# Negated softmax maxima carried by small DMAs into a spare row of two query copies

## The chip, the cores and the metric

The kernel runs on one core of one Trainium2 chip. The metric is the device time of one launch in microseconds (us). TensorE (PE) does the matrix products, VectorE (DVE) and ScalarE (ACT) the elementwise work, GpSimd (POOL) some more of it, and SyncE (SP) issues the loads and stores. PEld is TensorE's load of the stationary operand, which the profile lists apart.

## What is computed

For each of 64 images, with x of 256 tokens by 256 features and a context ctx of 120 tokens by 256, in float32:

```python
x = layernorm(x + attention(queries of x, keys and values of ctx))      # XA, 16 heads of width 16
memory = ctx
h = ln(memory); memory = memory + mha(h, h, bias enc_rel)               # ENC
memory = memory + relu(ln(memory) @ ff1.T + b1) @ ff2.T + b2            # feed-forward A
yn = ln(x); y = x + mha(yn, yn, bias dec_rel_self, causal)              # SA
y = y + mha(ln(y), memory, bias dec_rel_cross)                          # CA
y = y + relu(ln(y) @ ff1.T + b1) @ ff2.T + b2                           # feed-forward B
```

So an image has four attentions (XA, ENC, SA, CA) of 16 heads each. Each is `softmax(q k^T / 4 + bias) v`, and the softmax subtracts the greatest score of each query and head before the exponential.

## The kernel before

**Tiling.** An attention's queries and keys lie with the 256 features on partitions, in two chunks of 128. A chunk holds four groups of 32 rows, and a group holds two heads of 16 rows. The product of scores is made in row groups: four products, each on its own 32 rows of the array, write to four places of PSUM. As a group has two heads, the keys exist twice (`KM[a][:, c, v, :]`), once with the rows of the second head at zero and once with those of the first. ScalarE makes them from the projection with a scale and a bias per partition (`half_mask`, `bk_masked`, L837), so one query tile serves both heads.

**The maximum.** Scores are computed twice. A first time in bfloat16 (`mx`, L666, from `QR` and `KR`, the bfloat16 copies of queries and keys, and on top of the bias that `mb`, L653, writes), with queries on partitions: VectorE takes the maximum over the keys and writes it negated into `NM` (L958). TensorE turns `NM` (`mt`, L725), and ScalarE copies the result to `MT` (L845): in every group of 32 rows, row 2c+p holds the negated maxima of the head p of that group in chunk c.

**The scores.** The second time (`st`) is in float32, with keys on partitions. A unit fills two halves of the tile SC in PSUM. It begins with a product for each head that adds the negated maxima: the stationary operand is one column of the bfloat16 identity, spread over all keys, which picks row 2c+p of `MT` (L686). On top of it the product of keys and queries accumulates (L692). VectorE adds the bias (L969, L976), ScalarE takes the exponential (L811), and `pv` (L737) multiplies with the values. XA has two such units, ENC one, SA three and CA two: eight per image.

**Order.** Each engine has its order written out by hand as a string (`PE_ORDER` and so on). A step such as `st.CA.0/2` is the score unit 0 of CA with lag 2. The loop goes over passes; in pass `it` each step works on image `it` minus its lag. So a pass holds every step once, for different images, and the first and last passes hold only part of the steps. GP is a ring of four banks of PSUM for all products but the scores, SC a pair of double banks for `mb`/`mx` and `st` in turn, so a unit waits until VectorE (in XA's `st` ScalarE) has read the unit before. The weights are loaded anew for each image into a ring of four slots (`w_ring`, L563). SP waits for each slot in its own order, so a load that waits holds back all that stand behind it.

**Set-up.** Before the loop, tables of relative bias are built on VectorE, stored to HBM (`lines`) and read back in Toeplitz form (`tq`, `tk`, in `tables`), the value biases are folded into the output biases by 16 instructions on TensorE (L601), and the feed-forward weights are loaded.

Of the kernel before, what the change touches and what calls it, by code (L numbers as in the profile page):

```python
# [15 lines left out]
P = 128  # L16
# [69 lines left out]
def n_pv(a):  # L86
# [19 lines left out]
    mx.SA.2.0/2 mx.SA.2.1/2 pv.CA.1/3 mx.SA.0.1/2 mx.SA.0.0/2 o.CA/3 ln.D3/3 st.SA.0.0/2 nx.D3/3 st.SA.0.1/2
    f2.A/2 kr.XA/1 st.SA.1.0/2 st.SA.1.1/2 mx.XA.0.0/1 mx.XA.0.1/1 mx.XA.1.0/1 mx.XA.1.1/1 ln.E1/1 st.SA.2.1/2
    st.SA.2.0/2 kr.CA/2 pv.SA.0/2 nx.E1/1 pv.SA.1/2 o.SA/2 ln.D2/2 nx.D2/2 pv.XA.0/1 kr.ENC/1 pv.XA.1/1
    mx.ENC.0.0/1 mx.ENC.0.1/1 o.XA/1 ln.L0/1 st.ENC.0.1/1 nx.L0/1 st.ENC.0.0/1 f2.B.1/3 ln.D1/1 mx.CA.1.0/2
    mx.CA.1.1/2 nx.D1/1 f2.B.0/3 mx.CA.0.0/2 mx.CA.0.1/2 pv.ENC.0/1 st.CA.1.0/2 st.CA.1.1/2 o.ENC/1 kr.SA/1  # L110
# [156 lines left out]
def build(nc, x, ctxt, x_t, ctxt_t, wm, wff1, wff2, cols, rows, rel_up, rel_down, out):  # L267
    with ExitStack() as stack:
# [17 lines left out]
        half_mask = sb("half_mask", [P, 2])  # L286
        bk_masked = sb("bk_masked", [P, 4, KC, 2])
# [21 lines left out]
        QT = {a: sb("QT_" + PRE[a], [P, KC, queries(a)]) for a in range(4)}  # L309
# [5 lines left out]
        MT = {a: sb("MT_" + PRE[a], [P, queries(a)], BF16) for a in range(4)}  # L315
# [56 lines left out]
        loaded = {s[0]: signal(s[0] + "_landed", SP_LAG, [s], 16) for s in SP if s[0] != "w"}  # L372
# [3 lines left out]
        wo_loaded, cols_loaded, ff_loaded = sem("wo_loaded"), sem("cols_loaded"), sem("ff_loaded")  # L376
# [6 lines left out]
        zeroed = sem("zeroed")  # L383
# [136 lines left out]
        def _(sp):  # L520

            for r in range(3):
                sp.dma_start(rel_sb[:, r, 0, :], rel_up[r]).then_inc(toep, 16)
                sp.dma_start(rel_sb[:, r, 1, :], rel_down[r]).then_inc(toep, 16)
# [27 lines left out]
            def body(it):  # L552
                for s, seq in steps(SP, SP_LAG, it):
# [12 lines left out]
                    if s in early and first(seq):  # L566
                        continue
# [573 lines left out]
```

## Time and profile before

| | us |
|---|---|
| median of three runs | 4713.61 |
| lowest, highest | 4711.13, 4717.07 |
| the profiled execution's own time | 4714.77 |
| its span, first to last instruction | 4713.0 |
| PE busy | 4581.8 (97%) |
| DVE busy | 3768.3 (80%) |
| ACT busy | 2539.6 (54%) |
| POOL busy | 912.6 (19%) |
| DMA over the span | 349.60 MB, 74 GB/s |

The page gives the mean TensorE clock of the run as 0.991 of full speed. Busy time of PE is the union of its matmuls with modelled ends, so neighbours overlap a little: for what a group of matmuls costs, the distance from its start to the start of the next is the better reading. The time is that of one launch; its 64 images go through the passes one behind the other.

### The profile page before, as it was taken

How to read it: one execution, taken by the hardware profiler on the slowest of the kernel's cores; microseconds unless marked ns; L12 is line 12 of the kernel's file. 1: busy time of each engine (PE TensorE's matmuls, PEld its weight loads, DVE VectorE, ACT ScalarE, POOL GpSimd, SP SyncE). 2: the span in 40 equal slices, each digit the busy share in tenths (PEclk: the TensorE clock that was granted, in tenths of full speed). 3: DMA queues.
4: the chain of work that ended last, by engine and by line, in shares of the span. 5: the costliest groups of instructions: out<-in, count | busy, mean ns of one | idle time of the engine just before them, and what ended most of it. 6: DMA issues, size and time to landing. Idle time of an engine off the chain costs nothing.

```text
span 4713.0 us, 135283 instructions
## 1 busy us (share of the span) xinstructions
PE 4581.8 (97%) x51280; PEld 3334.9 (71%) x51280; DVE 3768.3 (80%) x6266; ACT 2539.6 (54%) x5057; POOL 912.6 (19%) x1287
## 2 busy tenths in 40 slices
PE   6999999999999999999999999999999999999997
PEld 4677777777777777777777777777777777777775
DVE  5888888888888888788888888887888888888884
ACT  3555555555555555555555555555555555555553
POOL 1121121212111211212121112112121221121120
PEclk8999999999999999999999999999999999999998
DMA  5222222222222222222222222222222222222220
GB/s 180 77 68 75 79 68 73 79 63 75 76 66 79 68 72 79 68 73 79 66 75 75 67 76 71 70 79 68 73 79 68 73 77 67 75 72 69 79 69 23
DMA packets 240079, 349.60 MB, mean 74 GB/s; under 512 B 44800, under 2 KB 108064, under 8 KB 239648
## 3 DMA queue, kind: packets, MB, share of 16 engines
q1 hardware_dynamic: 238688, 342.51, 24.6%
q10 hardware_dynamic: 1344, 6.43, 0.4%
q8 instruction: 33, 0.54, 0.0%
q14 instruction: 14, 0.11, 0.0%
HBM read 331.97 MB, written 16.89 MB: 74 GB/s over the span
## 4 chain that ended last, share of the span: by engine, by line
PE 88%; DVE 6%; issue 4%; DMA 0%; POOL 0%; ACT 0%; DVEq 0%; ACTq 0%; POOLq 0%; SPq 0%
PE GP L626 23%; PE GP L618 15%; PE GP L762 10%; PE GP L737 10%; PE SC L692 9%; PE GP L750 7%; PE SC L666 4%; PE SC L686 4%; PE SC L653 3%; PE GP L611 3%; DVE NM_xa L958 2%; DVE PR L969 1%; DVE OB L987 1%; PE GP L725 1%; DVE OB L992 1%
## 5 line engine op out<-in xcount | busy, mean ns | idle before, releaser
L811 ACT ACTIVATE PR<-PR 128x1024 f32<-128x1024 f32 (+2 forms) x768 | 792.2, 1048 | 315.6 <-DVE PR L976 182.8
L626 PE MATMUL GP<-ff_sb,HID 128*128 128x256 f32 (+1 forms) x3072 | 714.2, 386 | 1.7 <-ACT HID L850 1.7
L626 PEld LDWEIGHTS GP<-ff_sb,HID 128*128 128x128 f32 (+1 forms) x3072 | 561.5, 188 | 105.4 <-issue 12.5
L762 PE MATMUL GP<-YTF,ff_sb 128*128 128x256 f32 x2048 | 482.0, 384 | 1.1 <-ACT YTF L794 1.1
L958 DVE TENSOR_REDUCE NM_sa<-SC 128x4 bf16<-128x1024 f32 (+1 forms) x384 | 449.7, 1211 | 34.4 <-PE SC L666 31.3
L850 ACT ACTIVATE HID<-GP,col_sb 128x256 f32<-128x256 f32 (+1 forms) x1024 | 351.3, 424 | 148.7 <-PE GP L762 148.7
L762 PEld LDWEIGHTS GP<-YTF,ff_sb 128*128 128x128 f32 x2048 | 380.0, 191 | 69.9 <-ACT HID L850 20.6
L969 DVE TENSOR_TENSOR PR<-SC,tk_ca 120x1024 f32<-120x1024 f32 x256 | 301.4, 1219 | 116.6 <-PE SC L692 113.7
L969 DVE TENSOR_TENSOR PR<-SC,tk_sa 128x1024 f32<-128x1024 f32 x256 | 301.5, 1219 | 111.8 <-PE SC L692 111.8
L958 DVE TENSOR_REDUCE NM_xa<-SC 128x8 bf16<-128x960 f32 x256 | 284.4, 1152 | 83.6 <-PE SC L666 83.6
L987 DVE STREAM_TRANSPOSE OB<-GP 128x512 f32<-128x512 f32 x448 | 316.2, 706 | 15.9 <-PE GP L737 15.8
L811 ACT ACTIVATE PR<-SC 120x1024 f32<-120x1024 f32 x256 | 248.1, 1021 | 130.4 <-PE SC L692 130.4
L1027 POOL TENSOR_SCALAR veD<-mvD 128x2 f32<-128x2 f32 x192 | 36.7, 191 | 1427.1 <-DVE mvD L931 1427.1
L1027 POOL TENSOR_SCALAR veE<-mvE 120x1 f32<-120x1 f32 x128 | 24.5, 191 | 1348.0 <-DVE mvE L931 1348.0
L958 DVE TENSOR_REDUCE NM_ca<-SC 128x8 bf16<-128x960 f32 x256 | 282.7, 1146 | 1.3 <-PE SC L666 1.3
L762 PEld LDWEIGHTS GP<-ET,ff_sb 128*128 128x128 f32 x2048 | 238.2, 191 | 43.5 <-issue 42.2
L762 PE MATMUL GP<-ET,ff_sb 128*128 128x120 f32 x2048 | 261.4, 281 | 0.9 <-issue 0.9
L794 ACT ACTIVATE YT_sa<-GP,col_sb 128x256 f32<-128x256 f32 x128 | 65.2, 559 | 347.4 <-PE GP L611 347.4
L618 PE MATMUL GP<-YT_sa,w_ring 128*128 128x256 f32 x1024 | 246.0, 383 | 0.0
L794 ACT ACTIVATE YTF<-GP,col_sb 128x256 f32<-128x256 f32 x128 | 65.3, 560 | 319.7 <-PE GP L611 319.7
L618 PEld LDWEIGHTS GP<-YT_sa,w_ring 128*128 128x128 f32 x1024 | 189.9, 191 | 24.1 <-issue 0.4
L692 PE MATMUL SC<-QT_sa,KM_sa 32*128 32x128 f32 (+1 forms) x4096 | 203.8, 326 | 0.0
(187 smaller groups left out, 9055.6 us busy)
## 6 DMA issues: line engine op xcount, KB each, us to landing
w_ring<-in_wm SPq DMA_DIRECT2D x1024, 256.0 KB, 2.6
XT<-in_x_t SPq DMA_DIRECT2D x64, 256.0 KB, 2.8
X<-in_x SPq DMA_DIRECT2D x64, 256.0 KB, 2.7
out<-YF SPq DMA_DIRECT2D x64, 256.0 KB, 2.2
CT<-in_ctxt_t SPq DMA_DIRECT2D x64, 120.0 KB, 2.5
C<-in_ctxt SPq DMA_DIRECT2D x64, 120.0 KB, 2.2
ff_sb<-in_wff ACTq DMA_DIRECT2D x2, 2048.0 KB, 10.4
tk_sa<-lines SPq DMA_DIRECT2D x1, 2048.0 KB, 9.6
```

The source lines that it names most:

```text
L618: i = mm(b_[:, n * c:n * (c + 1)], w[:, k, P * c:P * (c + 1)], src[:, k, 0:n], start=k == 0, stop=k == KC - 1)
L626: i = mm(b_[0:nt, D * t:D * (t + 1)], src[:, k, nt * t:nt * (t + 1)], w[:, k, :], start=k == 0, stop=k == n_k - 1)
L666: i = mm(pair(halves[g // 2])[0:nt, g % 2, 2 * n * k:2 * n * (k + 1)].rearrange("p (v n) -> p v n", n=n), QR[a][r:r + 32, c, P * t:P * t + ...
L692: i = mm(pair(halves[g // 2])[0:nk, g % 2, at:at + nq], KM[a][r:r + 32, c, p, P * kt:P * kt + nk], QT[a][r:r + 32, c, q0:q0 + nq], start=F ...
L737: i = mm(b_[32 * v:32 * v + HD + 1, at:at + n], V[a][0:nk, kt, 8 * half + 4 * c + v, :], PR[0:nk, SLOT["st", a, u], half, nq * (4 * k + v) ...
L750: i = mm(b_[:, D * t:D * (t + 1)], src_q[:, c, P * t:P * (t + 1)], w[:, c, :], start=(c, t) == (0, 0), stop=(c, t) == (KC - 1, TQ - 1))
L762: i = mm(b_[:, n * m:n * (m + 1)], ff1_sb[:, e, k, at:at + P], src[:, k, 0:n], start=k == 0, stop=k == KC - 1)
L811: nc.scalar.activation(dst, src, ACT.Exp).then_inc(p_ready["sem"][ACT_LAG[s]], 1)
L850: i = nc.scalar.activation(HID[a][:, mi, :], b_[:, n * m:n * (m + 1)], ACT.Relu, bias=col("enc_ff1" if a == "A" else "dec_ff1", mi), scale ...
L958: nc.vector.tensor_reduce(dst[:, :, 2 * cs[0]:2 * cs[0] + w], pair(s)[0:nt, :, 0:w * n].rearrange("p j (m n) -> p j m n", n=n), AX.X, ALU. ...
L969: i = tt(slot[0:nk, :].rearrange("p (m n) -> p m n", n=nq), pair(s)[0:nk].rearrange("p j (v n) -> p (j v) n", n=nq), tk[a][0:nk, h0:h0 + 4 ...
L987: nc.vector.transpose(OB[:].rearrange("p m d -> p (m d)"), b_[:, 0:512]).then_inc(turned["sem"][lag], 1)
```

## The change

The scores are no longer begun with the one-hot products. Each attention now has two copies of its queries (`QT[a][:, p, c, :]`). Copy p serves the heads p. In it one row of each group of 32, that of the other head's first feature (row 16(1-p)), is overwritten with the negated maxima, by four small DMAs per attention straight from `MT` (now float32): each moves 4 rows of 256 (ENC: 120) numbers. The keys, which are zero in the other head's rows, get a one in that row through `bk_masked`, so one product makes both the score and the subtraction. ScalarE writes the projected queries twice; the bfloat16 copy of the keys is made by two multiplications with a mask (`half_one`), which take the one out again, where one cast stood. A step `mv` on SP issues the DMAs, and `st` waits for them.

With it all five orders are new, their lags go up to 4 where they went up to 3, and the set-up is arranged anew: SP loads the first matrices ahead of everything else, tables and weights come between the first loads of the ring, GpSimd fills `V` and `NM`, and the folding of value biases stands just ahead of the first `mx`.

```diff
 PE_ORDER = """
-    mx.SA.2/2 et.ff/2 pv.CA.1/3 f1.A.1/2 mb.SA.0/2 mx.SA.0/2 f1.A.0/2 o.CA.0/3 mt.SA/2 o.CA.1/3 st.SA.0/2 f2.A/2
+    st.CA.0/4 pv.CA.1/4 et.ENC/2 k.XA/1 v.XA/1 st.SA.1/3 pv.CA.0/4 k.ENC/2 q.ENC/2 st.SA.0/3 v.SA/3 q.XA/1
...
 SP_ORDER = """
-    ldC/1 w.o.XA/1 ldX/1 w.q.CA/2 w.v.ENC/1 w.v.CA/2 w.o.ENC/1 w.k.SA/1 w.q.SA/1 store/3 ldXT/0 ldCT/0 w.q.XA/0
+    ldCT/1 ldXT/1 w.v.SA/3 w.q.XA/1 w.o.CA/4 w.o.SA/3 w.k.CA/3 w.v.ENC/2 w.q.CA/3 mv.ENC/2 w.q.SA/2 w.k.SA/2
...
-        QT = {a: sb("QT_" + PRE[a], [P, KC, queries(a)]) for a in range(4)}
+        QT = {a: sb("QT_" + PRE[a], [P, 2, KC, queries(a)]) for a in range(4)}
...
-        MT = {a: sb("MT_" + PRE[a], [P, queries(a)], BF16) for a in range(4)}
+        MT = {a: sb("MT_" + PRE[a], [P, queries(a)]) for a in range(4)}
...
+                    if kind == "mv":
+                        a = s[1]
...
+                        wait(sp, (act_done, ("mt", a), seq))
+                        settle(sp)
+                        for c in range(KC):
+                            for p in range(2):
+                                sp.dma_start(QT[a][16 * (1 - p):P:32, p, c, :], MT[a][2 * c + p:P:32, :]).then_inc(
+                                    max_landed[a]["sem"][SP_LAG[s]], 16)
                         continue
...
-                        wait(pe, (act_done, ("mt", a), seq), *(pair_free(x, it) for x in halves))
-                        for k, c, p in heads:
-                            for g in range(4):
-                                r, at = 32 * g, LQ * p + nq * k
-                                one = r + 2 * c + p
-                                mm(pair(halves[g // 2])[0:nk, g % 2, at:at + nq],
-                                   identb[r:r + 32, one:one + 1].broadcast_to([32, nk]), MT[a][r:r + 32, q0:q0 + nq],
-                                   start=(k, p) == (0, 0), stop=False, tile_position=(r, 0))
+                        wait(pe, (max_landed[a], ("mv", a), seq), *(pair_free(x, it) for x in halves))
                         for k, c, p in heads:
                             for g in range(4):
                                 r, at = 32 * g, LQ * p + nq * k
                                 i = mm(pair(halves[g // 2])[0:nk, g % 2, at:at + nq],
-                                       KM[a][r:r + 32, c, p, P * kt:P * kt + nk], QT[a][r:r + 32, c, q0:q0 + nq],
-                                       start=False, stop=(k, p) == (len(cs) - 1, 1), tile_position=(r, 0))
+                                       KM[a][r:r + 32, c, p, P * kt:P * kt + nk], QT[a][r:r + 32, p, c, q0:q0 + nq],
+                                       start=True, stop=True, tile_position=(r, 0))
...
                         for c in range(KC):
-                            i = nc.scalar.activation(QT[a][:, c, 0:w], b_[:, w * c:w * (c + 1)], ACT.Identity,
-                                                     bias=col(PRE[a] + "_bq", c), scale=1.0)
+                            for p in range(2):
+                                i = nc.scalar.activation(QT[a][:, p, c, 0:w], b_[:, w * c:w * (c + 1)], ACT.Identity,
+                                                         bias=col(PRE[a] + "_bq", c), scale=1.0)
...
+            tt(bk_all, bk_all, max_row[:].rearrange("p (o v) -> p o v", o=1).broadcast_to([P, 8, 2]), ALU.add).then_inc(bk_made, 1)
...
-                        cp(KR[a][:, :, :, 0:w], KM[a][:, :, :, 0:w][:, :, :, ::-1]).then_inc(kr_ready["sem"][lag], 1)
+                        for p in range(2):
+                            i = ts(KR[a][:, :, p, 0:w], KM[a][:, :, p, 0:w][:, :, ::-1], half_one[:, p:p + 1], None, ALU.mult)
+                        i.then_inc(kr_ready["sem"][lag], 1)
```

In TensorE's row before, near the end of a pass, the two score units of CA stood among SA's and XA's projections (SC is the tile of scores, GP the ring of banks):

```order
L686 MATMUL SC<-MT_ca,identb 120x256 x8
L692 MATMUL SC<-QT_ca,KM_ca 120x256 x8
L626 MATMUL GP<-w_ring,ET 120x256 x2
L618 MATMUL GP<-YT_sa,w_ring 128x256 x4
L686 MATMUL SC<-MT_ca,identb 120x256 x8
L692 MATMUL SC<-QT_ca,KM_ca 120x256 x8
L618 MATMUL GP<-XT,w_ring 128x256 x4
L618 MATMUL GP<-CT,w_ring 128x120 x4
L653 MATMUL SC<-tq_sa,identb 32x512 x16
```

In the changed kernel the row runs over the end of a pass (the two L490 rows are the loop's own branch), from `mt` of SA to the projections of the next image's XA:

```order
L775 MATMUL GP<-identb,NM_sa 128x128 x2
L800 MATMUL GP<-w_ring,XT 128x256 x2
L812 MATMUL GP<-ET,ff_sb 128x120 x8
L490 REGISTER_ALU
L490 COMPARE_AND_BRANCH
L742 MATMUL SC<-QT_ca,KM_ca 120x256 x8
L787 MATMUL GP<-PR,V_ca 17x256 x8
L665 MATMUL GP<-ident,XE_E 128x120 x2
L672 MATMUL GP<-CT,w_ring 128x120 x4
L680 MATMUL GP<-w_ring,CT 120x256 x2
```

A unit is eight products in place of sixteen, with no rows from `MT`; the unit 0 of CA has moved to the start of the pass, lag 4, and `k.XA`, which reads CT, now comes four steps behind it.

On SP, before, between the loads of C and those of the next image's XT and CT (`w_ring` rows are weights):

```order
L576 DMA C<-in_ctxt 120x256
L563 DMA w_ring<-in_wm 128x512
L584 DMA X<-in_x 128x2x256
L563 DMA w_ring<-in_wm 128x512 x6
L588 DMA out<-YF 128x2x256
L580 DMA XT<-in_x_t 128x2x256
L572 DMA CT<-in_ctxt_t 128x2x120
L563 DMA w_ring<-in_wm 128x512 x9
```

The same place in the changed kernel:

```order
L600 DMA w_ring<-in_wm 128x512
L614 DMA QT_ca<-MT_ca 4x256 x4
L637 DMA out<-YF 128x2x256
L614 DMA QT_sa<-MT_sa 4x256 x4
L600 DMA w_ring<-in_wm 128x512
L621 DMA CT<-in_ctxt_t 128x2x120
L629 DMA XT<-in_x_t 128x2x256
L600 DMA w_ring<-in_wm 128x512 x7
L614 DMA QT_enc<-MT_enc 4x120 x4
```

Four rows with four DMAs each have come in per pass. The load of CT now stands behind the DMAs of SA's maxima, and one load of weights, where it stood behind the store and XT; `k.XA` stands close behind it on TensorE.

On VectorE, before, the copy of SA's keys and what stood around it (L969 adds the bias to CA's scores):

```order
L969 TENSOR_TENSOR PR<-SC,tk_ca 120x1024 x2
L1001 TENSOR_TENSOR C<-GP,C 120x256
L982 CAST KR_sa<-KM_sa 128x1024
L927 BN_STATS st6E<-C 120x6
L931 BN_AGGR mvE<-st6E 120x2
L969 TENSOR_TENSOR PR<-SC,tk_ca 120x1024 x2
L942 TENSOR_SCALAR XE_E<-C,mvE,rstdE 120x256
L958 TENSOR_REDUCE NM_sa<-SC 128x2x2 x2
```

And in the changed kernel, early in a pass (L1028 adds the bias to SA's scores, L1010 takes ENC's maxima):

```order
L1028 TENSOR_TENSOR PR<-SC,tk_sa 128x1024 x2
L1035 TENSOR_SCALAR KR_enc<-KM_enc,half_one 128x2x120 x2
L1035 TENSOR_SCALAR KR_xa<-KM_xa,half_one 128x2x120 x2
L991 TENSOR_SCALAR X<-X,mvL,rstdL 128x256 x2
L1010 TENSOR_REDUCE NM_enc<-SC 120x2x4 x2
L1055 TENSOR_TENSOR Y_ca<-GP,Y_ca 128x512
L976 BN_STATS st6D<-Y_ca 128x6 x2
L980 BN_AGGR mvD<-st6D 128x2 x2
```

Each copy of keys is two instructions, and the ones of ENC and XA now stand one behind the other ahead of ENC's maxima.

## Rows read from the trace of the kernel before

**Rows 1.** The page: busy time (section 1) and the chain's shares by engine (section 4).

```profile
PE 4581.8 (97%) x51280; PEld 3334.9 (71%) x51280; DVE 3768.3 (80%) x6266; ACT 2539.6 (54%) x5057; POOL 912.6 (19%) x1287
...
PE 88%; DVE 6%; issue 4%; DMA 0%; POOL 0%; ACT 0%; DVEq 0%; ACTq 0%; POOLq 0%; SPq 0%
```

**Rows 2.** Timeline of PE in one pass: start, us, what, count, idle before.

```profile
2400.93 0.38 PE L666 MATMUL SC<-KR_xa,QR_xa 32*128 32x240 bf16 x8
...
2405.04 1.50 PE L737 MATMUL GP<-PR,V_sa 128*17 128x256 f32 x32
2406.47 0.40 PE L686 MATMUL SC<-MT_sa,identb 32*128 32x256 bf16 x8
2406.70 1.03 PE L692 MATMUL SC<-QT_sa,KM_sa 32*128 32x256 f32 x16
...
2416.61 0.43 PE L686 MATMUL SC<-MT_xa,identb 32*120 32x256 bf16 x8
2416.88 1.03 PE L692 MATMUL SC<-QT_xa,KM_xa 32*120 32x256 f32 x16
2417.84 1.06 PE L737 MATMUL GP<-PR,V_xa 120*17 120x256 f32 x16
2418.83 2.04 PE L618 MATMUL GP<-ET,w_ring 128*128 128x120 f32 x16
...
2459.49 2.04 PE L762 MATMUL GP<-ET,ff_sb 128*128 128x120 f32 x16
2461.38 1.04 PE L750 MATMUL GP<-w_ring,YT_ca 128*128 128x256 f32 x4
2462.43 0.28 PE L725 MATMUL GP<-identb,NM_sa 128*128 128x128 bf16 x2
...
2464.85 3.71 PE L626 MATMUL GP<-ff_sb,HID 128*120 128x256 f32 x16
2468.40 0.60 PE L611 MATMUL GP<-ident,YF 128*128 128x128 f32 x4
...
2472.91 0.38 PE L666 MATMUL SC<-KR_xa,QR_xa 32*128 32x240 bf16 x8
```

**Rows 3.** Groups by form, PE: busy us, mean ns of one.

```profile
L686 PE MATMUL SC<-MT_xa,identb 32*120 32x256 bf16 x1024 | 56.2, 294 | 2.2 <-ACT PR L811 1.6 <-ACT MT_xa L845 0.7
```

**Rows 4.** Chain of waits in the same pass: start, us, what.

```profile
2442.72 0.36 PE SC L686 x8
```

**Rows 5.** Groups by form, ACT.

```profile
L831 ACT ACTIVATE QT_sa<-GP,col_sb 128x256 f32<-128x256 f32 x128 | 53.7, 470 | 131.4 <-PE GP L618 131.4
```

**Rows 6.** Groups by form, DVE.

```profile
L982 DVE CAST KR_sa<-KM_sa 128x1024 bf16<-128x1024 f32 x64 | 43.7, 682 | 0.7 <-ACT KM_sa L837 0.7
...
L942 DVE TENSOR_SCALAR XN_D<-X,mvD,rstdD 128x256 f32<-128x256 f32 x128 | 46.5, 405 | 1.2 <-POOL rstdD L1030 1.2
```

**Rows 7.** Timeline of SP in the same pass.

```profile
2440.08 0.38 SPq L572 DMA_DIRECT2D CT<-in_ctxt_t  x1
```

**Rows 8.** DMA issues: count, KB each, median us to landing.

```profile
CT<-in_ctxt_t SPq DMA_DIRECT2D x64, 120.0 KB, 2.5
...
lines_back<-KR_sa ACTq DMA_DIRECT2D x2, 12.0 KB, 2.6
```

**Rows 9.** Timeline of DVE in the same pass, with its idle time before.

```profile
2444.03 2.35 DVE L969 TENSOR_TENSOR PR<-SC,tk_ca 120x1024 f32<-120x1024 f32 x2 [1.72 <-PE SC L692]
```

**Rows 10.** Chain of waits at the start.

```profile
3.10 8.76 DMA row_sb<-in_rows
...
19.40 7.65 DMA w_ring<-in_wm
```

**Rows 11.** Timeline of the start: SP and PE.

```profile
20.26 6.97 SPq L543 DMA_DIRECT2D tq_enc<-lines_back  x7
...
29.15 0.58 PE L666 MATMUL SC<-KR_xa,QR_xa 32*128 32x240 bf16 x8
...
36.13 0.69 PE L686 MATMUL SC<-MT_xa,identb 32*120 32x256 bf16 x8 [0.66 <-ACT MT_xa L845]
```

More of the change, by code:

```diff
@@ L104 @@
+    mt.SA/2 f1.A.0/2 st.CA.1.1/3
 """
 DVE_ORDER = """
[L106 to L110, printed above, removed]
@@ L534, in _, with ahead_of_matrix, feed_forward @@
                     sp.dma_start(to[:], of_[nb0].rearrange("b (c p) k -> p (b c) k", p=P)).then_inc(done, 16)
+            def ahead_of_matrix(n):
+                if n == 0:
+                    load_first("ldXT", XT, x_t)
+                elif n == 1:
+                    load_first("ldCT", CT, ctxt_t)
+                elif n == 2:
+                    load_first("ldC", C, ctxt)
+                elif n == 4:
+                    load_first("ldX", X, x)
+                    for a in range(4):
+                        sp.dma_start(wo[:, a].rearrange("p c n -> p (c n)"), wm[:, 4 * a + 3]).then_inc(wo_loaded, 16)
+                    sp.wait_ge(built, 6)
+                    for r in range(3):
+                        sp.dma_start(lines[r], line[r][0:H]).then_inc(lines_out, 16)
+                        sp.dma_start(lines_back[r], line_back[r][H:2 * H]).then_inc(lines_out, 16)
+                    sp.dma_start(row_sb[:].rearrange("p r d -> p (r d)"),
+                                 bass.AP(rows.tensor, 0, [[0, P], [1, len(ROWS) * D]])).then_inc(rows_loaded, 16)
+                elif n == 6:
+                    tables(ENC)
+                elif n == 8:
+                    tables(SA)
+                elif n == 10:
+                    feed_forward(0)
+                elif n == 12:
+                    tables(CA)
+                elif n == 14:
+                    feed_forward(1)
+            def feed_forward(e):
+                sp.dma_start(ff1_sb[:, e].rearrange("p c n -> p (c n)"), wff1[:, e]).then_inc(ff_loaded, 16)
+                sp.dma_start(ff2_sb[:, e].rearrange("p c n -> p (c n)"), wff2[:, e]).then_inc(ff_loaded, 16)
             def tables(a):
@@ L1017, in _ @@
             nc.gpsimd.memset(exponent[:], -0.5).then_inc(ident_made, 1)
+            for a in range(4):
+                nc.gpsimd.memset(V[a][:], 1.0).then_inc(ones_made, 1)
+                nc.gpsimd.memset(NM[a][:], 0.0).then_inc(zeroed, 1)
             pool.wait_ge(ident_made, 3)
-            pool.wait_ge(bo_added, 4)
             def inverse_deviation(s, seq):
@@ L1048, in body @@
                     else:
+                        if first(seq):
+                            pool.wait_ge(bo_added, 4)
                         dst = src = C[0:LK, :, :]
```

153 lines of the change are left out of this document (84 added, 69 removed).

## The prediction, made before the changed kernel was run

> **What bounds the kernel now.** I read the page first: busy time, then the chain's shares. TensorE is busy 97% of the span and is 88% of the chain that ended last; VectorE is busy 80%, ScalarE 54% [rows 1]. Shares are averages, so the next view is the timeline of TensorE in one middle pass. The first maxima product of XA stands at 2400.93 and again at 2472.91 us [rows 2]: a pass takes 71.98 us. Nearly every row of it starts where the last ends; the page's 4713.0 - 4581.8 = 131 us without a matmul lie mostly at both ends of the run. 64 passes make 4606.7 us, and 106 us of the span are the filling and draining of the pipeline and the set-up. So TensorE is the bound, and what is taken from it comes off the time as long as nothing else becomes late.
>
> VectorE has 3768.3/64 = 58.9 us of work per pass, ScalarE 39.7, so they would allow a pass of 60. But they work in a fixed order: VectorE stood idle for 1.72 us waiting for scores [rows 9], and elsewhere TensorE waits for it.
>
> The profiled execution took 4714.8 us, 1.2 above the median of 4713.6. I make the sum against 4714.8.
>
> **The products that go.** Each pass has eight groups of one-hot products (L686): XA 2, ENC 1, SA 3, CA 2. The groups by form give XA's two as 56.2 us busy for 1024 instructions, 0.44 us per group of 8 [rows 3]. That is too much as a price: it holds the modelled end of the last product, beside which the next group already runs. The timeline shows the distance of starts: 2406.47 to 2406.70 is 0.23 us in SA, 2416.61 to 2416.88 is 0.27 in XA [rows 2]. SA's three at 0.23 and the five others at about 0.265 make 2.02 us per pass. From above the chain bounds it, which puts 0.36 us on such a group [rows 4]: eight would be 2.9. From below: the group that now comes first may pay what the one-hot group paid for it. L692 takes 0.96 us behind L686 (2416.88 to 2417.84), and the comparable 16 float32 products of L737, which stand alone, take 0.99 (2417.84 to 2418.83) [rows 2]. If each score unit goes from 0.96 to 0.99, 8 x 0.03 = 0.24 is lost and 1.78 left. I take 2.02, since it is measured on the group itself: 64 x 2.02 = 129 us. The ends are 64 x 1.78 = 114 and 64 x 2.9 = 186.
>
> TensorE's first product in 32-row tiles behind a full-array one starts without a visible gap in the timeline [rows 2]. The Trainium skill ("TensorEngine Tiling (Array Packing)", Key Properties) says that a change of tiling mode drains the engine, and both L686 and L692 are in that mode. By that rule the drain stays and only the streaming goes, which is the lower end above.
>
> **What comes in on ScalarE and VectorE.** Queries are written twice: two more activations per attention of 470 ns [rows 5], for ENC fewer columns, at most 8 x 0.47 = 3.8 us per pass on ScalarE. That makes 43.5 us of some 70, beside TensorE's work. It delays the bfloat16 copy of the queries by up to 0.9 us per attention; in the new order other products stand between. On VectorE the cast of SA's keys takes 682 ns [rows 6]; it becomes two instructions of half the width. A TENSOR_SCALAR of 256 columns with a per-partition operand takes 405 ns [rows 6]. If the new ones run at the cast's rate the pass gains some 0.15 us per attention, 0.6 in all; if at the rate that 405 ns suggests, up to 1.2 for the four attentions. VectorE has 60 us of work in a pass of 70 then: 86%. Its order is tight where the pass wraps: it adds X, takes the moments, and only then the bias of CA's unit 0, while TensorE comes back for the same banks some 4 us later.
>
> **What comes in on SP.** 16 more issues per pass. One takes 0.38 us [rows 7], so 6.1 us of an engine that mostly waits. What counts is the time from the turned maxima to the scores. Before: turn, copy, product. Now: copy (0.4), four issues (4 x 0.38 = 1.5), landing. No such DMA is in the trace; the nearest are the 12 KB stores of the set-up, 2.6 us from issue to landing [rows 8]. Together 4.5 us. The tightest place by the new order is ENC, where f2.A, yt.ff and pv.SA.1 stand between: 3.55 (2464.85 to 2468.40), 0.60 and 1.43 (2405.04 to 2406.47) [rows 2], together 5.6 us. It is covered with 1.1 us to spare; the other three have more products between. Without that cover a score unit would be late by what is missing, in each pass.
>
> The trace has small transfers landing as late as large ones: 12 KB in 2.6 us, 120 KB in 2.5 [rows 8]. The Trainium skill ("DMA: Bandwidth & Descriptors", Rules for kernel authors) says that below 64 KB one pays mostly overhead and should coalesce, which speaks against 16 transfers of 4 KB; another rule there says that the fixed part overlaps if one issues early and waits late. By the first alone each attention would show its 4.5 us on TensorE, 4 x 4.5 x 64, over 1100 us; by the second none. The order decides for the second.
>
> Queued behind these issues is another wait. At the wrap SP has mv.SA, then one load of weights, then CT, which k.XA needs. mt.SA is followed on TensorE by half an output projection (1.05, from 2461.38 to 2462.43), half of f1.A (1.89, from 2459.49 to 2461.38), a score unit (0.96) and a pv (0.99) [rows 2] and a transposition of two products: 4.9 us plus that, about 5.2. Behind mt.SA: its own end and the copy 0.6, six issues at 0.38 without the last one's own, 1.9, landing of CT 2.5 [rows 8]: 5.0. This fits with nothing to spare, and may cost 0 to 0.5 us per pass.
>
> **Sum of new waits.** For the wrap (CT 0 to 0.5, VectorE 0 to 0.7) I take 0.45 us per pass, a little under the middle: 29 us. The ends are 0 and 1.2 x 64 = 77.
>
> **The ends of the run.** At the start TensorE waited for the table of rows until 11.9 us (8.76 on the chain) and later 7.65 us for the third weight matrix; the first maxima stood at 29.15, the first scores at 36.13 [rows 10, 11]. Now the first two matrices go first and rows come later: up to 15 us better. Against it: the first mv stands on SP behind ENC's tables (7 issues took 6.97 us [rows 11]), and in filling and draining the 4.2 us detour lies open, up to six times, 25 us; a further lag moves work between partial passes and adds none. Ends -15 and +25, and I take 0.
>
> Sum: 4714.8 - 129 + 29 + 0 = 4615, and 1.2 less for the median: 4613 us.
>
> **Rivals.**
> 1. The whole 0.36 goes and no wait is new. 64 x 2.9 = 186: 4528; with part of it, some 4560. For it: the chain's row; against: starts measured on the same rows say 0.23 to 0.27.
> 2. VectorE sets the pace at places. Its work rises where TensorE's falls, from 82% to 86% of a pass, and one SC pair is free only after 2.4 us of VectorE. At 1.5 us of new waits per pass in place of 0.45: 4613 + 67 = 4680. Against: it had idle stretches of 1.7 us [rows 9].
> 3. Slower: CT lands late at the wrap, as it stands behind four small DMAs, and k.XA stops TensorE in each pass. The point from which it decides is a wait of 2.0 us, the whole gain. At 3 us: 4714 - 129 + 192 = 4777. Against: it needs CT to land in 5.5 us in place of 2.5.
> 4. The same within 0.2%: waits of about 2.0 us per pass, spread. 4714.
>
> A difference below 0.2%, 9 us, can't be told from none here.
>
> **Chances.** Forecast (4590 to 4650) 0.62; rival 1 (below 4590) 0.17; rival 2 (4650 to 4700) 0.13; rival 4, 0.03; rival 3, 0.05. Faster is the first three, 0.92; same 0.03; slower 0.05. The range takes most of rivals 1 and 2: 4560 to 4685.
>
> **What would show it.** In the profile after: no L686 rows, and a pass of 70.4 us (4613 - 106 over 64) in TensorE's timeline. The score unit (L742) should go on at 0.96 to 0.99 us from start to start; more is the lower end of the first term. TensorE's idle time with SP's CT as releaser at k.XA shows rival 3 or its small form; idle before L742 with the DMA of QT as releaser shows an open detour, at ENC first. Idle before L742, L710 or L723 with VectorE as releaser, and VectorE without idle, is rival 2. KR's rows show 400 or 600 ns for SA's halves. The first L723 should stand at about 20 us. The forecast is wrong if the pass is above 71 or below 69.9 us, or if the ends of the run take 30 us more or less than 106.

## The result, and the profile after

The changed kernel took 4775.3 us (median of 4 runs, 4769.2 to 4779.6); the kernel before took 4715.3 (4 runs, 4711.1 to 4718.8) beside it. The ratio is 1.0127, 95% interval 1.0109 to 1.0144: **slower by 1.3%**. The forecast was 4613 and the range ended at 4685, so both missed, and the side with a chance of 0.05 came. The profiled executions have spans of 4713.0 and 4777.8 us, 64.8 apart; the readings below account for these.

The page of the kernel after (busy time and the chain's shares by engine; [rows 1] has the same lines of before):

```profile
PE 4452.5 (93%) x46160; PEld 3278.3 (69%) x46160; DVE 3876.4 (81%) x6517; ACT 2674.4 (56%) x5569; POOL 912.5 (19%) x1295
...
PE 70%; DVE 12%; issue 8%; DMA 4%; SPq 4%; POOL 1%; ACT 1%; DVEq 0%; POOLq 0%; ACTq 0%
```

TensorE lost 5120 instructions and 129 us of busy time, just what the first term of the forecast took off (by chance: the products removed account for less, as the experiments show), yet the span grew by 65. So time in which TensorE stands still has grown by some 194 us. In the chain its share fell from 88% to 70%, and SP's queue and DMAs, at nothing before, have 8% between them.

The windows view cuts both runs at the first and at the last full pass (columns: us; busy us and instructions of PE, PEld, DVE, ACT and POOL; TensorE's clock; DMA share; GB/s). Before:

```profile
0.00:153.70 153.70, 101.33 (x1062) 70.22 (x1062) 89.34 (x186) 57.29 (x112) 20.99 (x37) 0.83 0.51 160
153.70:4542.80 4389.10, 4340.59 (x48895) 3162.53 (x48883) 3580.50 (x5920) 2419.17 (x4823) 869.80 (x1220) 1.00 0.25 73
4542.80:4713.00 170.20, 139.85 (x1343) 102.11 (x1335) 98.43 (x162) 63.16 (x124) 21.77 (x30) 0.91 0.11 34
```

After:

```profile
0.00:197.20 197.20, 124.94 (x1068) 85.20 (x1068) 103.02 (x205) 66.42 (x139) 26.80 (x49) 0.78 0.43 129
197.20:4622.10 4424.90, 4202.79 (x43986) 3100.56 (x43985) 3682.39 (x6163) 2544.84 (x5308) 866.89 (x1220) 1.00 0.25 73
4622.10:4777.80 155.70, 124.79 (x1112) 92.51 (x1111) 90.96 (x152) 63.11 (x124) 18.80 (x26) 0.96 0.12 37
```

The start is longer by 43.5 us, the 61 full passes by 35.8 (71.95 us each before, 72.54 after), and the end is shorter by 14.5. In the full passes TensorE is busy for 138 us less (2.26 per pass) and idle for 174 us more (48.5 before, 222.1 after: 2.85 per pass). The passes should have brought the whole gain, and they lost.

Where TensorE is idle stands in the waits view (engine, line, what it waited for: us in total, times, longest). After, the first four:

```profile
PE GP L672 <- DMA CT<-in_ctxt_t: 101.3, 64, 5.9
PE GP L665 <- DVE XN_D L991: 97.9, 127, 1.8
PE GP L665 <- DVE YF L991: 20.5, 63, 3.9
PE SC L723 <- DVE KR_ca L1035: 20.2, 62, 0.4
```

Per pass that is 1.6 us for CT at `k.XA`, 1.2 and 0.33 for the normalised rows XN_D, ahead of SA and of CA (the line counts both), 0.27 for the last LayerNorm's output YF, and 0.33 for CA's keys. No wait for QT's DMAs is among them; two stand further down the view, 4.1 and 3.9 us, once each and both at the start. The timeline of TensorE in a middle pass shows them in place (start, us, what, count, idle before it):

```profile
2402.27 0.66 PE L665 MATMUL GP<-ident,YF 128*128 128x128 f32 x4 [0.27 <-DVE YF L991]
...
2420.43 0.65 PE L665 MATMUL GP<-ident,XN_D 128*128 128x128 f32 x4 [1.20 <-DVE XN_D L991]
...
2446.66 1.14 PE L742 MATMUL SC<-QT_ca,KM_ca 32*120 32x256 f32 x16
2447.73 0.28 PE L775 MATMUL GP<-identb,NM_sa 128*128 128x128 bf16 x2
...
2474.43 0.66 PE L665 MATMUL GP<-ident,YF 128*128 128x128 f32 x4 [0.26 <-DVE YF L991]
```

The pass (2402.27 to 2474.43) is 72.16 us. A score unit takes 1.07 us from start to start (2446.66 to 2447.73), where L686 and L692 together took 1.23 [rows 2]: the products taken out cost 0.27, and what stays has grown by 0.11.

The same accounting for all rows, worked out from the starts of the timeline for typical passes in the middle of the run (own time is start to next start, without the idle time that the timeline lists before the next; us per pass):

| | before | one-hot method in the new orders | after | after, CT ahead |
|---|---|---|---|---|
| score products (one-hot ones with them) | 9.83 | 9.84 | 8.58 | 8.57 |
| all other rows of TensorE | 61.8 | 59.7 | 60.0 | 59.8 |
| idle | 0.3 | 1.9 | 3.6 | 2.1 |
| pass | 71.97 | 71.41 | 72.18 | 70.46 |

The second and fourth columns are experiments below. So the method itself took 1.25 us off a pass, the new orders another 1.8 (which the forecast did not have), and the waits gave 3.25 back. Some 0.5 of the 1.8 are gaps too short for the timeline to list: the windows view has TensorE idle for 0.80 us per pass before (48.5 over 61), where the listed waits are 0.3; after, both give 3.6. The mean of 72.54 is above this pass, for 11 of the 61 are 1.5 to 2.2 us longer; what goes with that, the first experiment shows.

### The profile page after: what moved, and what is told of

Its sections match the earlier page's. It is cut to its first block, busy times and chain, and to the rows that moved or that the text cites. A ratio compares the mean times of both kernels' runs of the same rounds, so it can differ in the third digit from the quotient of the medians.

```text
span 4777.8 us, 126993 instructions
## 1 busy us (share of the span) xinstructions
PE 4452.5 (93%) x46160; PEld 3278.3 (69%) x46160; DVE 3876.4 (81%) x6517; ACT 2674.4 (56%) x5569; POOL 912.5 (19%) x1295
## 4 chain that ended last, share of the span: by engine, by line
PE 70%; DVE 12%; issue 8%; DMA 4%; SPq 4%; POOL 1%; ACT 1%; DVEq 0%; POOLq 0%; ACTq 0%
PE GP L680 17%; PE GP L672 13%; PE SC L742 10%; PE GP L787 9%; PE GP L800 7%; PE GP L812 5%; DMA CT<-in_ctxt_t 3%; PE GP L665 3%; DVE PR L1021 3%; SPq L614 3%; PE SC L723 3%; PE SC L710 2%; DVE XN_D L991 2%; DVE st6D L976 2%; DVE YF L991 2%
## 5 line engine op out<-in xcount | busy, mean ns | idle before, releaser
L812 PE MATMUL GP<-YTF,ff_sb 128*128 128x256 f32 x2048 | 475.8, 381 | 1.1 <-ACT YTF L838 1.1
L1010 DVE TENSOR_REDUCE NM_sa<-SC 128x4 bf16<-128x1024 f32 (+1 forms) x384 | 448.7, 1208 | 8.5 <-PE SC L723 1.8
L812 PEld LDWEIGHTS GP<-YTF,ff_sb 128*128 128x128 f32 x2048 | 385.8, 191 | 52.0 <-ACT YTF L838 1.5
L1041 DVE STREAM_TRANSPOSE OB<-GP 128x512 f32<-128x512 f32 x448 | 317.1, 708 | 74.4 <-PE GP L787 69.4
L1010 DVE TENSOR_REDUCE NM_ca<-SC 128x8 bf16<-128x960 f32 x256 | 283.6, 1148 | 74.1 <-PE SC L723 74.1
L1010 DVE TENSOR_REDUCE NM_xa<-SC 128x8 bf16<-128x960 f32 x256 | 287.9, 1146 | 47.8 <-PE SC L723 47.8
L890 ACT COPY MT_sa<-GP 128x256 f32<-128x256 f32 x64 | 24.0, 375 | 512.8 <-PE GP L775 512.8
L672 PE MATMUL GP<-YT_sa,w_ring 128*128 128x256 f32 x1024 | 258.7, 396 | 1.1 <-ACT YT_sa L838 1.1
L812 PEld LDWEIGHTS GP<-ET,ff_sb 128*128 128x128 f32 x2048 | 249.5, 192 | 7.0 <-issue 0.2
L812 PE MATMUL GP<-ET,ff_sb 128*128 128x120 f32 x2048 | 249.1, 275 | 0.0
L742 PE MATMUL SC<-QT_sa,KM_sa 32*128 32x256 f32 (+1 forms) x4096 | 226.5, 347 | 6.1 <-DVE PR L1021 5.6
L1046 DVE TENSOR_TENSOR OB<-OB,rden 128x256 f32<-128x256 f32 x448 | 190.3, 425 | 15.5
```

Of the source, the lines that this page charges most:

```text
L672: i = mm(b_[:, n * c:n * (c + 1)], w[:, k, P * c:P * (c + 1)], src[:, k, 0:n], start=k == 0, stop=k == KC - 1)
L742: i = mm(pair(halves[g // 2])[0:nk, g % 2, at:at + nq], KM[a][r:r + 32, c, p, P * kt:P * kt + nk], QT[a][r:r + 32, p, c, q0:q0 + nq], star ...
L812: i = mm(b_[:, n * m:n * (m + 1)], ff1_sb[:, e, k, at:at + P], src[:, k, 0:n], start=k == 0, stop=k == KC - 1)
L1010: nc.vector.tensor_reduce(dst[:, :, 2 * cs[0]:2 * cs[0] + w], pair(s)[0:nt, :, 0:w * n].rearrange("p j (m n) -> p j m n", n=n), AX.X, ALU. ...
L1041: nc.vector.transpose(OB[:].rearrange("p m d -> p (m d)"), b_[:, 0:512]).then_inc(turned["sem"][lag], 1)
```

## The experiments

**1. CT ahead of SA's maxima.** Theory A: the wait for CT at the wrap is the main loss, and behind it passes in which TensorE's clock falls. Rival B: take CT away and the same time comes back at VectorE's waits.

```diff
 SP_ORDER
-    ldCT/1 ldXT/1 w.v.SA/3 ... store/4 mv.SA/2
+    ldXT/1 w.v.SA/3 ... store/4 ldCT/0 mv.SA/2
```

> The changed kernel, with one step of SP's order moved: the load of CT stands ahead of the four DMAs of SA's maxima and the load of weights, not behind them (and so works one image ahead). Theory A (the queue on SP at the wrap is the loss): the 1.6 us per pass that k.XA waits for CT go, and with them the stretches of half clock that follow this wait in some 12 of 61 passes; 61 x 1.6 + 12 x 1.8 = 119 us, so about 4656 us, faster than before. Theory B (VectorE paces the new order, and the wait only absorbs it): the wait for CT goes but another on VectorE takes its place, 4740 to 4775 us. A pass of 72.5 becomes 70.6 by A, 72 or more by B.

Measured: 4649.4 us (4648.7 to 4651.6), ratio to before 0.9866 [0.9849, 0.9882]. That is 126 us under the changed kernel, and faster than before. One load, moved ahead of four small ones, turns the sign of the whole change.

The chain of waits of the changed kernel through one wrap shows why (start, us, what):

```profile
268.59 0.39 ACT MT_sa L890
...
269.05 0.52 SPq L614
...
270.70 0.49 SPq L614
...
272.12 3.18 DMA CT<-in_ctxt_t
...
```

The copy, four issues at 0.5 us of which the first and last are shown, then a load of weights and the turn of the loop (left out here), and CT, which landed at 275.30; `k.XA` starts at 275.43. The middle pass has the same in the timelines of SP and of TensorE:

```profile
2448.54 2.24 SPq L614 DMA_DIRECT2D QT_sa<-MT_sa  x4
2450.91 0.35 SPq L600 DMA_DIRECT2D w_ring<-in_wm  x1
2452.03 0.40 SPq L621 DMA_DIRECT2D CT<-in_ctxt_t  x1
...
2454.58 0.59 PE L672 MATMUL GP<-CT,w_ring 128*128 128x120 f32 x3 [1.45 <-DMA CT<-in_ctxt_t]
```

From `mt.SA` (2447.73) to `k.XA` (2454.58) it is 6.85 us, where the forecast had 5.0: 0.8 to the first issue (0.6 in the forecast), 3.5 from there to CT's issue (1.9), 2.55 to land (2.5). The 3.5 hold 0.8 us in which SP turns its loop, between the weights and CT. TensorE's own work in between is 5.4 us, as forecast (5.2). With CT ahead, the timeline of TensorE has no idle time there:

```profile
2448.96 1.06 PE L672 MATMUL GP<-CT,w_ring 128*128 128x120 f32 x8
```

The 126 us are more than the 101 us that the waits view gave to CT. Most of the rest goes with the clock. In the changed kernel, windows of one pass from the wrap on:

```profile
270.00:276.00 6.00, 4.24 (x51) 2.91 (x50) 5.77 (x11) 4.80 (x8) 0.90 (x2) 1.00 0.41 106
276.00:279.00 3.00, 3.00 (x22) 2.07 (x24) 0.89 (x3) 2.51 (x8) 0.00 (x0) 0.63 0.33 102
279.00:282.00 3.00, 3.00 (x37) 1.62 (x29) 1.95 (x2) 0.00 (x0) 0.00 (x0) 0.80 0.33 87
```

TensorE stood still for 1.8 of the first 6 us, and in the next 6 the granted clock is 0.63 and 0.80 of 2.4 GHz: part of that stretch ran at 1.2 GHz, though TensorE was busy throughout. Passes of this kind take 73.7 to 74.4 us in place of 72.2, in 11 of 61, some 21 us in all: in each of them the granted clock of the 9 us behind the wait for CT is 0.81, in the 50 others 1.00. With CT ahead, all full passes take 70.46 us within 0.03. The waits for CT thus cost this kernel about a quarter more than their own length.

Theory A holds: 119 us were expected of it. Of B, nothing: XN_D's wait at SA stayed at 1.19 us (from 1.20).

**2. LayerNorm of D ahead of XA's second maxima.** CT stays ahead. XN_D is made by VectorE once the moments have gone through GpSimd; the moments now stand one step earlier.

```diff
 DVE_ORDER
-    mx.XA.0.1/1 mx.XA.0.0/1 mx.XA.1.0/1 ln.D1/2 mx.XA.1.1/1 kr.CA/3 nx.D1/2
+    mx.XA.0.1/1 mx.XA.0.0/1 ln.D1/2 mx.XA.1.0/1 mx.XA.1.1/1 kr.CA/3 nx.D1/2
```

> As the kernel with CT ahead, and on VectorE the moments of D1 move two steps ahead, to between the two pairs of XA's maxima, where VectorE was idle for 0.7 us; the normalisation D1 stays where it is. Theory A: the wait of the transposition of XN_D for it, 1.2 us per pass at SA, shrinks by half or more, 0.6 to 1.0 us x 61 = 35 to 60 us, so 4600 to 4620 us. Rival: its second half is VectorE running slow beside GpSimd (the two normalisations took 1.68 us in place of 0.73), and it is as slow a little earlier: gain under 20 us.

Measured: 4621.8 us (4620.1 to 4623.7), ratio 0.9807 [0.9791, 0.9824]; 27.5 us less than experiment 1, between the two expectations. The pass is 70.05 us, 0.41 less. The larger part of that is not the wait aimed at: TensorE's wait for CA's keys, 0.32 us a pass in experiment 1, is gone. The wait for XN_D only fell from 1.19 to 0.99 us, and the timelines of TensorE and VectorE show what holds it now:

```profile
2048.90 0.65 PE L665 MATMUL GP<-ident,XN_D 128*128 128x128 f32 x4 [0.99 <-DVE XN_D L991]
...
2045.73 1.44 DVE L1035 TENSOR_SCALAR KR_ca<-KM_ca,half_one 128x240 bf16<-128x240 f32 x2
2047.10 1.68 DVE L991 TENSOR_SCALAR XN_D<-X,mvD,rstdD 128x256 f32<-128x256 f32 x2
```

XN_D starts the moment CA's keys are done, and both are slow: XN_D takes 0.84 us each, against 0.405 in [rows 6], and 240 columns of CA's keys 0.72, where XA's, of the same shape, take 0.34. The next experiment asks why.

**3. GpSimd's long additions moved off these two.** In the changed kernel GpSimd adds rows of biases while VectorE makes CA's keys and XN_D. The timelines of VectorE and GpSimd there:

```profile
2417.64 1.06 DVE L1035 TENSOR_SCALAR KR_ca<-KM_ca,half_one 128x240 bf16<-128x240 f32 x2
2418.62 1.68 DVE L991 TENSOR_SCALAR XN_D<-X,mvD,rstdD 128x256 f32<-128x256 f32 x2
...
2417.80 0.76 POOL L1127 TENSOR_TENSOR C<-C,row_sb 120x256 f32<-120x256 f32 x1
2418.52 1.31 POOL L1127 TENSOR_TENSOR YF<-Y_ca,row_sb 128x512 f32<-128x512 f32 x1
```

Theory A: VectorE is slow because GpSimd reads and writes beside it. Rival B: the instructions are slow whatever GpSimd does. Experiment 2 with a short step put ahead of the additions:

```diff
 POOL_ORDER
-    ... ln.D1/2 add.enc_bo/2 add.dec_ff2/4 add.ca_bo/3 add.sa_bo/2 ln.E2/2 add.enc_ff2/2 ...
+    ... ln.D1/2 add.enc_bo/2 ln.E2/2 add.dec_ff2/4 add.ca_bo/3 add.sa_bo/2 add.enc_ff2/2 ...
```

> The kernel with CT ahead and D1's moments ahead, and GpSimd's three long additions (of the biases dec_ff2, ca_bo, sa_bo) behind its step ln.E2, so that it is idle while VectorE makes the keys' copy of CA and the normalisation D1. Theory (VectorE runs slow beside GpSimd): KR_ca goes from 0.57 to about 0.34 us each and the two normalisations from 1.68 to about 0.75 us, so the wait of TensorE for XN_D at SA (1.0 us per pass) goes: 61 x 1.0 = 60 us, 4560 to 4575. Rival (VectorE is simply late there, whatever GpSimd does): 4610 or more.

Measured: 4594.7 us (4592.5 to 4596.9), ratio 0.9746 [0.9730, 0.9762], and a pass of 69.54. The gain of 27 us is half of what was expected, and more than B allows. The groups by form on VectorE (busy us, mean ns of one | idle before) of the changed kernel:

```profile
L991 DVE TENSOR_SCALAR XN_D<-X,mvD,rstdD 128x256 f32<-128x256 f32 x128 | 107.6, 880 | 0.2 <-POOL rstdD L1086 0.2
...
L1035 DVE TENSOR_SCALAR KR_ca<-KM_ca,half_one 128x240 bf16<-128x240 f32 x128 | 67.3, 566 | 5.8 <-ACT KM_ca L882 5.8
...
L1035 DVE TENSOR_SCALAR KR_xa<-KM_xa,half_one 128x240 bf16<-128x240 f32 x128 | 38.0, 339 | 1.8 <-ACT KM_xa L882 1.8
```

and of this experiment:

```profile
L991 DVE TENSOR_SCALAR XN_D<-X,mvD,rstdD 128x256 f32<-128x256 f32 x128 | 46.8, 408 | 0.0
...
L1035 DVE TENSOR_SCALAR KR_ca<-KM_ca,half_one 128x240 bf16<-128x240 f32 x128 | 37.8, 338 | 5.8 <-ACT KM_ca L882 5.8
```

The same instruction takes 880 or 408 ns, and CA's keys 566 or 338, by what GpSimd does beside it. XA's keys, of the same shape, took 339 ns in the changed kernel too, where no long addition ran. VectorE's order is that of experiment 2, so its place in the pass is not what made it fast. The Trainium skill ("GPSIMD Engine Reference", Specifications) says that GpSimd shares its SBUF interfaces with VectorE and contends with VectorE's instructions in a 2-port mode or with two SBUF inputs. The traces agree that VectorE's instructions are slower beside GpSimd's (880 against 408 ns); in which mode they ran is not shown.

XN_D's wait ahead of SA is gone. The rest of the gain stopped at a wait that was hidden before, in TensorE's timeline of this experiment:

```profile
2066.36 1.14 PE L742 MATMUL SC<-QT_ca,KM_ca 32*120 32x256 f32 x16 [0.29 <-DVE NM_sa L1010]
```

That is 0.3 us per pass, 18 us in all. Another 0.2 us a pass went into longer distances at L812's products (11.09 us per pass, from 10.84). With the 1.03 us that XN_D's waits lost (1.36 to 0.33), this makes the 0.51 that the pass gained.

**4. Only the products taken out.** This measures what the forecast's first term is worth by itself: the kernel before, with its orders, without the one-hot products. The maxima aren't subtracted, and the exponential's scale is 0.05 so that values stay finite; nothing else differs.

```diff
-                        for k, c, p in heads:
-                            for g in range(4):
-                                r, at = 32 * g, LQ * p + nq * k
-                                one = r + 2 * c + p
-                                mm(... identb[r:r + 32, one:one + 1].broadcast_to([32, nk]), MT[a][...], ...)
-                                       start=False, stop=(k, p) == (len(cs) - 1, 1), tile_position=(r, 0))
+                                       start=True, stop=True, tile_position=(r, 0))
```

> The kernel before without the one-hot products: the subtraction of the maxima is left out, and the exponential has a scale of 0.05 so that it stays finite. Nothing else is changed: orders, lags, VectorE and ScalarE as before. It measures what the removed products are worth by themselves. The prediction's term: 2.02 us per pass, 4714 - 129 = 4585 us. From the trace of the changed kernel, where the products left take 1.07 us in place of 0.96: 0.16 us per unit, 1.3 us per pass, 4714 - 83 = 4631 us. If L692 shows 1.07 us here too, the lengthening comes from the missing product ahead of it and not from the new copies of the queries.

Measured: 4674.4 us (4671.2 to 4677.5), ratio 0.9915 [0.9899, 0.9932]: 41 us less than before, where the forecast's first term is 129. TensorE's timeline:

```profile
2423.85 1.14 PE L685 MATMUL SC<-QT_ca,KM_ca 32*120 32x256 f32 x16
2424.92 0.48 PE L626 MATMUL GP<-w_ring,ET 128*120 128x256 f32 x1
```

The unit takes 1.07 us here as well, with one copy of the queries and no DMAs. So its growth has nothing to do with the new method. The weight loads say what it is. Before, then after (columns as above; PEld is the loading of weights):

```profile
2416.61 0.19 PEld L686 LDWEIGHTS SC<-MT_xa,identb 32*120 32x120 bf16 x8 [0.33 <-ACT PR L811]
2416.77 0.73 PEld L692 LDWEIGHTS SC<-QT_xa,KM_xa 32*120 32x120 f32 x16
2417.84 0.56 PEld L737 LDWEIGHTS GP<-PR,V_xa 120*17 120x17 f32 x16 [0.34 <-issue]
```

```profile
2446.66 0.73 PEld L742 LDWEIGHTS SC<-QT_ca,KM_ca 32*120 32x120 f32 x16
```

Before, L692's loads began at 2416.77, while L686's products ran, and its first product came at 2416.88 [rows 2], 0.11 us later. After, loads and products both start at 2446.66: behind full-array products the first loads of 32-row tiles lie open. The Trainium skill ("TensorEngine Tiling (Array Packing)", Key Properties) has that a change of tiling mode drains the engine; the trace agrees so far as in these rows no load of a new mode starts ahead of its own first product. The 0.11 us fit the change of the unit, but were not tested apart from it. With eight units a pass, 0.16 in place of 0.25 each makes 1.25 us a pass or 80 us a run. So the removed products had covered 0.11 us of their neighbours' weight loads.

Of these 80 us only 41 are seen. TensorE, now earlier, waits for VectorE in new places (0.8 us of listed idle time a pass, for 0.3 before), the bias product of CA's maxima (L653) among them with 16.9 us in all, and its other rows take 0.2 us more.

**5. The same with the flags as before.** In experiment 4 each product also starts and ends its own accumulation. To see if that is the 0.11 us, the flags of the first and last product were put back.

> The kernel before without the one-hot products as in b1 (subtraction left out, scale 0.05), but with the start and stop flags of one accumulation per bank as before. If L692 takes 1.07 us from start to start here as with the flags of the change, the flags play no part and the 0.1 us is the first load of weights, which the one-hot products had hidden; if it takes 0.96, the flags did it.

Measured: 4670.2 us (one run), and the unit still takes 1.07. The flags are not it.

**6. New orders with the old method.** The orders, lags and set-up of the changed kernel with one-hot products, one copy of the queries, the whole cast of the keys, and no maxima by DMA. Theory A gives the time before; rival B says that the orders are bad whatever the method.

```diff
 SP_ORDER
-    ... mv.ENC/2 ... mv.XA/1 ... mv.CA/3 store/4 mv.SA/2
+    ... store/4
```

> The new orders, lags and set-up with the old method: one-hot products, one copy of the queries, the keys cast in one instruction, no DMAs of maxima on SP. Theory A (the loss comes from the DMAs' place on SP): the wait for CT is gone, as nothing stands ahead of it, and the one-hot products cost 8 x (0.25 - 0.1) = 1.2 us per pass more: about 4778 - 119 + 73 + less VectorE work (-20) = 4710 us. Theory B (the new order itself is slow): 4780 us or more. On the start: if the first 197 us of the changed kernel (154 before) come from lags up to 4, this kernel too reaches its first full pass at 185 us or later; if from the DMAs' detours, at 165 or earlier.

Measured: 4742.7 us (4735.9 to 4750.9), ratio 1.0068 [1.0052, 1.0085], between A and B. The passes are mixed: 45 of 61 take 71.4 us, 0.5 less than before, the others 72.8 to 76. The table above has the first kind in its second column. It shows that the lower own time of TensorE's other rows (59.7, from 61.8) comes with the orders and not with the method. Against the last column (70.46), it also shows what the method is worth in these orders with CT out of the way: 0.95 us a pass, 1.25 less own time and 0.2 to 0.3 more in waits and other rows. The waits view has what is against it, without any maxima in SP's queue:

```profile
PE GP L665 <- DVE XN_D L995: 110.8, 126, 1.8
...
PE SC L743 <- issue: 21.8, 12, 3.0
```

So XN_D's wait belongs to the new orders. The second row is a stall of up to 3.0 us at the turn of the loop, 12 times, that ends with nothing that the profile shows; its cause stays open. The longer passes are these 12 and four with a stall at the same place that ends with ScalarE's HID.

The start is the orders' as well. A marker is the first product on YF of the kernel's first sample, which stands at 166.88 us before and at 222.90 after. Here:

```profile
212.54 0.66 PE L665 MATMUL GP<-ident,YF 128*128 128x128 f32 x4
```

**7. The new set-up alone.** The kernel before, with the set-up of the changed one (matrices first, rows and tables later).

```diff
+                elif n == 4:
+                    load_first("ldX", X, x)
...
+                elif n == 6:
+                    tables(ENC)
```

> The orders and lags of the kernel before and its method (one-hot products, one query copy), with the new set-up alone. It splits the later first full pass (197 us in the changed kernel, 154 before; 46 us later also in the kernel with new orders and one-hot products). Theory (lags up to 4 cost it): the set-up alone gains or is neutral, 4700 to 4715 us. Rival (the new set-up costs it, its loads of weights and tables standing in SP's one queue): 4740 to 4760.

Measured: 4718.1 us (10 runs, 4711.9 to 4721.1), ratio 1.0006 [0.9996, 1.0016]: no difference. The marker:

```profile
170.05 0.60 PE L664 MATMUL GP<-ident,YF 128*128 128x128 f32 x4
```

3 us later than before. So the set-up by itself does not account for the marker's 56 us. 46 of them are there in experiment 6, with the new orders and lags and no DMA of maxima. With all DMAs of maxima but CT ahead of them (experiment 1) it is 47, so the other 9 go with CT's place in SP's queue and not with the detour:

```profile
213.98 0.66 PE L665 MATMUL GP<-ident,YF 128*128 128x128 f32 x4 [0.27 <-DVE YF L991]
```

**8. The new method in the old orders.** Maxima by DMA, two copies of the queries, split keys and the new set-up, but in the orders of before, with each `mv` where its place in SP's old order allows.

```diff
 SP_ORDER (old)
+    ... ldX/1 mv.XA/1 w.q.CA/2 ... w.k.SA/1 mv.ENC/1 w.q.SA/1 ... w.q.XA/0 mv.CA/2 ... w.o.SA/1 mv.SA/1 ...
```

> The new method in the orders of the kernel before: only the four mv steps are put into SP's order, each as early as its queue allows. It lays the detour open. From the changed kernel's trace: copy 0.4, four issues of 0.5, landing about 2.5, with gaps 5.1 us from the turned maxima to the scores, and between them stand o.CA.1 (1.0) in SA, pv.SA.1 (1.4) in XA, v.ENC (1.0) and k.SA (1.9) in CA. Stalls of 4.1, 3.7, 4.1 and 3.2, about 15 us per pass, some stretches of half clock behind them on top: 4714 - 83 + 64 x 15 = 5590 us or more. If the landing were quicker than 1.5 us, under 5350.

Measured: 5711.7 us (5691.5 to 5719.6), ratio 1.2112 [1.2079, 1.2145], a little worse than expected. The new set-up, neutral in experiment 7, is not the cause. The waits view:

```profile
PE SC L741 <- DMA QT_enc<-MT_enc: 242.4, 64, 9.5
PE SC L741 <- DMA QT_sa<-MT_sa: 183.0, 64, 4.0
PE SC L741 <- DMA QT_xa<-MT_xa: 146.7, 63, 4.0
PE SC L741 <- DMA QT_ca<-MT_ca: 139.2, 64, 4.2
```

These are 11.1 us per pass in four waits (15 were expected), 711 us in all. The timeline has the whole detour of one attention, from the turned maxima to the scores:

```profile
2411.30 0.23 PE L774 MATMUL GP<-identb,NM_enc 120*128 120x120 bf16 x1
...
2416.28 1.11 PE L741 MATMUL SC<-QT_enc,KM_enc 32*120 32x120 f32 x32 [3.68 <-DMA QT_enc<-MT_enc]
```

Here it is 5.0 us, and for the other three of this pass 4.0 to 4.2. The clock takes more on top: the run's mean granted clock is 0.937 (0.991 before), and TensorE's own rows take 74.5 us a pass, for 71.6 before, though the one-hot products are gone. In the middle pass the granted clock is 0.72 to 0.88 in windows of 6 us behind or around each of the four waits, and 1.00 in most others. It is the price that the new orders avoid: in the changed kernel none of these waits is left in the full passes. The orders belong to the method; they were drawn too tight in two other places.

## Why the prediction was wrong, by its own steps

**The products that go.** Mis-sized. 2.02 us per pass was forecast; the runs give 1.25, below even the lower end of 1.78. The lower end asked the right question (what does the group pay that now comes first?), but took its answer from L737. That is another product: its stationary operands have 17 columns, and 16 loads of them take 0.56 us where those of the keys take 0.73 (experiment 4). The unit went to 1.07 us and not to 0.99. A step missing altogether is that the new orders take 1.8 us per pass off TensorE's other rows. The two together are 3.05 us, more than the 2.02 of the forecast: with the waits that it had, the kernel would have been faster than forecast, and it was the waits that turned the sign. Which handovers make up the 1.8 was not taken apart; the largest are the products of L750 (6.1 to 5.7 us per pass) and L762 (11.1 to 10.8).

**The detour of the maxima.** Right. About 4.5 us were expected; experiment 8 exposes 4.0 to 5.0, and the orders cover it in the steady state. Its issue was mis-sized, 0.38 us for 0.49 to 0.52, which mattered in the next step.

**The wrap.** The place and the mechanism were named (CT behind SA's four DMAs, "fits with nothing to spare"), and the size was wrong: 0 to 0.5 us became 1.6, for two reasons shown in SP's rows: a small DMA's issue takes 0.5 and with its gap 0.56 us in place of 0.38, and SP turns its loop between the weights and CT. In some passes a landing of 3.2 us comes on top. Rival 3 had this as the slower case with 4777 us, close to what came, but its condition, 3 us of waiting in each pass, did not come. That the time is near its own is luck: it was reached by another sum.

**VectorE's part of the new waits.** Mis-sized too. The sum of new waits was 0.45 us per pass with 1.2 as its end, and it is 3.25. Rival 2 (VectorE sets the pace at places) was half of the truth: 2.1 us per pass of waits for XN_D, YF and keys. Its total of 60 us of work per pass was right (3682.39 over 61 passes, 60.4), and no use: what counted was where LayerNorm's steps stand in its order, and that its instructions take up to twice their time beside GpSimd's additions. [rows 6] gave 405 ns for XN_D, of an order in which nothing ran beside it. The trace of before held a sign of this in another group of the same form, on fewer rows, which ran in part beside such additions (groups by form):

```profile
L942 DVE TENSOR_SCALAR XE_E<-C,mvE,rstdE 120x256 f32<-120x256 f32 x128 | 134.1, 1047 | 2.2 <-POOL rstdE L1030 2.2
```

**The clock.** No term. 21 us of the passes, and a slower start (granted clock 0.78 for 0.83).

**The ends of the run.** Mis-sized: 29 us in sum (43.5 - 14.5), for 0 with ends of -15 and +25. "A further lag moves work between partial passes and adds none" is the sentence that failed. Ahead of the first full pass TensorE's work now stands in three pieces (about 6 to 46, 47 to 120 and 120 to 197 us), where before there were two (27 to 77 and 77 to 154 us) behind a few first products. Four of these five partly filled passes took 50 to 77 us and the fifth 40, where a full one takes 72: what is missing from a pass hardly shortened it. Experiment 6 puts 46 us of the marker's delay on orders and lags together; that it is the further lag alone is argued and not shown.

By the sum: forecast -129 + 29 + 0; measured 61 x (-1.25 - 1.8 + 3.25) + 21 + 29 = 62, against spans that are 64.8 apart.

The test of the mechanism is experiment 3: the changed kernel with three edits of its orders reaches 4594.7 us, 2.5% under before. Not tried were orders with fewer lags, where some 40 us of the start may lie (an estimate from the 43.5 above).

## What to carry to other kernels

A removed instruction is worth the time between what stands before it and what comes after it once it is gone, and its neighbour may have used it as cover. When a change puts issues on a queue, list each load queued behind them with its deadline, with the issue time of that kind of DMA and the landing seen at that place; a load that everything waits for goes ahead of the small ones. And a total of an engine's work says little on a fixed order: take the durations beside what will run at the same time, and add a price for stalls, since TensorE's granted clock fell behind some of them.

## What the runs showed of the hardware

- A DMA of 4 rows within SBUF took SP 0.49 to 0.52 us to issue; one of 120 KB from memory 0.38 to 0.40.
- VectorE's TENSOR_SCALAR of 256 float32 columns took 408 or 880 ns, and one of 240 columns 338 or 566, by whether GpSimd's long additions ran beside it.
- A group of 16 products in 32-row tiles took 1.07 us from start to start behind full-array products and 0.96 behind others in 32-row tiles; in the first case its weight loads started with it, in the second 0.11 us ahead.
- In 11 of 61 passes TensorE's stall at CT (1.5 to 2.0 us) was followed by 9 us at a mean granted clock of 0.81; in 50 the same stall (0.8 to 2.2 us) was not. What decides which, the runs don't tell.
